# Thirty-two filler matmuls taken out ahead of the key products of a decoder layer

## The chip, the cores and the metric

The kernel runs on all eight cores of one Trainium2 chip. The chip has two dies, with cores 0 to 3 on one and 4 to 7 on the other. The metric is the device time of one execution in microseconds (us), which is that of the slowest core. The cores exchange nothing, so each runs at its own pace from its first load to its last store.

## What is computed

One decoder layer over x of shape (2, 256, 512), with a context of shape (2, 512, 512), in float32:

```python
x = _layernorm(x + self_attention(x))      # 32 heads of 16, causal, q, k, v and output projections with biases
x = _layernorm(x + cross_attention(x, ctx))  # one head; the context, Q and K are RMS-normalised
x = _layernorm(x + ffn(x))                 # gate, up and down products on values rounded to 8 bits, SiLU
```

The change touches only the start of the self-attention, `k = x @ Wk.T + bk`.

## The kernel before

Each core computes 64 rows of the output. Four cores share a batch element, and each of them computes all 256 keys and values of that element for itself, so no core waits for another. All work is written out by hand, engine by engine, with semaphores between the engines; an engine runs its instructions in the order in which they stand.

TensorE (the function that begins at line 202) starts by waiting for `zeros`, a one-column tile that VectorE clears at line 676. It then issues fillers: `keep_busy` (L204 to L207) multiplies a 128x128 operand of zeros by 256 columns of zeros, in bf16, into a bank that nobody reads. After 32 of them come the keys. The key matrix is computed in four blocks of 128 features, and each block is a sum over four chunks `k` of the 512 input features. The first two blocks go chunk by chunk as the loads `first0` to `first3` arrive (L337 to L342). Each of these loads holds one chunk of x and half a chunk of the key weights. One product of 128x256 is two MATMUL instructions in the trace, since the operands are float32: the eight products of the first two blocks are 16 instructions. The other two blocks need the load `rest` (L343 to L345). Then come the queries from `wq` (L346 to L349, helper L310) and the values from `wv` (L350 on, helper L238), with the scores (L231) between them.

The loads go through two queues, `first0` and `first2` through SyncE's, followed by `small`, `rest`, `wq`, `wv`, the context and the later weights in that order (L180 to L196), `first1` and `first3` through ScalarE's (L528). None of them waits for compute. ScalarE copies the finished key blocks to SBUF and adds the bias (L487 to L489). `keep_busy` is called seven more times later in the program (L420, L433, L435, L438, L454, L457 and L468), and these calls all stay.

The start of TensorE's program, which sets the order of the work around the change:

```python
            pe.wait_ge(done["zeros"], 1)
            keep_busy(START_BUSY, busy_bank)
            for k in range(KC):
                pe.wait_ge(loaded[f"first{k}"], 16)
                for c in range(2):
                    ins = key_product(c, k)
```

Of the kernel before, what the change touches and what calls it, by code (L numbers as in the profile page):

```python
# [36 lines left out]
ATT_SCALE = HD ** -0.5  # L37


START_BUSY, SOFTMAX_BUSY, NORM_BUSY, QUANT_BUSY, INNER_BUSY = 32, 10, 22, 6, 14  # L40


COLUMNS = 8
# [11 lines left out]
def decoder_core(nc, a, out):  # L55
    pe, act, dve, pool = nc.tensor, nc.scalar, nc.vector, nc.gpsimd

    with ExitStack() as ctx:
# [66 lines left out]
        probt_bank, av_bank, busy_bank = bank[4:6], bank[7], bank[6]  # L125
# [76 lines left out]
        def _(_pe):  # L202

            def keep_busy(times, dst):  # L204
                for _ in range(times):
                    pe.matmul(dst[:, 0:2 * P], zeros[:].to_broadcast([P, P]), zeros[:].to_broadcast([P, 2 * P]),  # L206
                              start=True, stop=True)  # L207
# [125 lines left out]
                ins.then_inc(done["stats_both"], 1)  # L333

            pe.wait_ge(done["zeros"], 1)
            keep_busy(START_BUSY, busy_bank)
            for k in range(KC):  # L337
                pe.wait_ge(loaded[f"first{k}"], 16)
                for c in range(2):
# [579 lines left out]
```

## Time and profile before

| | us |
|---|---|
| median of three runs (range) | 97.14 (96.4 to 97.25) |
| the profiled execution | 97.77 |
| its span, from the first to the last instruction of the slowest core | 96.0 |
| spans of the eight cores | 93.6 to 96.0 |
| TensorE busy, share of the span | 86.2 (90%) |
| VectorE, ScalarE, GpSimd busy | 40.4, 32.3, 23.5 |

The profiled execution is 0.63 us above the median, and 1.8 us of it lie outside the span. The page describes core 3, the slowest. TensorE is the engine with the most work, and matmuls overlap their predecessors, so that a busy share of 90% is not an engine at its peak. The row PEclk of the page is the clock that TensorE was granted, in tenths of its full 2.4 GHz, for 40 equal slices of the span; at a granted clock of 0.50 it runs at 1.2 GHz. What a filler costs, what the first products wait for, and which load comes last is read from the order of TensorE's instructions and the landings of the loads.

### The profile page before, as it was taken

The numbers are of one execution on the slowest core, as the hardware profiler recorded it, in microseconds if no ns is written. First come the engines' busy times: TensorE is split into PE (matmuls) and PEld (weight loads), VectorE is DVE, ScalarE is ACT, GpSimd is POOL, SyncE is SP. The second block draws the span as 40 slices with busy tenths as digits, with TensorE's granted clock in tenths as the row PEclk, the third lists the DMA queues.
The fourth block names the chain that finished last, engine by engine and source line by source line (L and its number), as shares of the span: only waits on it lengthen the run. The fifth ranks groups of instructions, "written<-read, shape, count | busy, mean of one in ns | idle before, by whom it ended". The sixth has DMA issues, their size and how long they took to land.

```text
span 96.0 us, 1342 instructions; the slowest of 8 cores (93.6 to 96.0 us)
## 1 busy us (share of the span) xinstructions
PE 86.2 (90%) x495; PEld 57.4 (60%) x495; DVE 40.4 (42%) x125; ACT 32.3 (34%) x89; POOL 23.5 (24%) x35
## 2 busy tenths in 40 slices
PE   6999599999999589999999999999968999698840
PEld 4788386443534378688776668645536687386430
DVE  0000000227537545998073792835122147847231
ACT  3200311006699998246262202402543020241020
POOL 6400000000000999500909999300000000000000
PEclk9999988888888885688888888888888888888885
DMA  0999999999999999972000000000000000000001
GB/s 23 256 225 290 314 352 294 328 367 293 310 345 334 304 184 104 155 154 64 0 0 0 0 0 0 0 0 0 7 0 0 0 0 0 0 7 0 0 0 55
DMA packets 2886, 11.43 MB, mean 119 GB/s; under 512 B 320, under 2 KB 704, under 8 KB 1984
## 3 DMA queue, kind: packets, MB, share of 16 engines
q1 hardware_dynamic: 2592, 10.82, 40.1%
q10 hardware_dynamic: 288, 0.52, 2.0%
q8 instruction: 4, 0.07, 0.3%
q14 instruction: 2, 0.02, 0.1%
HBM read 11.21 MB, written 0.13 MB: 118 GB/s over the span
## 4 chain that ended last, share of the span: by engine, by line
PE 73%; DMA 10%; ACT 8%; DVE 4%; issue 2%; SPq 1%; DVEq 0%; ACTq 0%
PE bank L302 14%; PE bank L310 12%; DMA rest_sb<-rest 10%; PE bank L206 8%; PE bank L238 7%; PE bank L210 5%; PE bank L268 4%; PE bank L282 4%; ACT probs_sb L494 4%; PE bank L231 3%; PE bank L255 3%; PE bank L430 2%; PE bank L451 2%; PE bank L332 2%; SPq L178 1%
## 5 line engine op out<-in xcount | busy, mean ns | idle before, releaser
L206 PE MATMUL bank<-zeros_sb 128*128 128x256 bf16 x100 | 15.9, 324 | 0.9 <-DVE zeros_sb L676 0.9
L302 PE MATMUL bank<-fn_hl_sb,xwk_hl_sb 128*128 128x512 f32 x48 | 14.5, 449 | 0.0
L206 PEld LDWEIGHTS bank<-zeros_sb 128*128 128x128 bf16 x100 | 11.3, 119 | 4.6 <-issue 1.1
L302 PEld LDWEIGHTS bank<-fn_hl_sb,xwk_hl_sb 128*128 128x128 f32 x48 | 9.9, 220 | 2.6 <-issue 1.1
L238 PE MATMUL bank<-wv_sb,first_sb 128*128 128x512 f32 x16 | 9.7, 728 | 0.0
L494 ACT ACTIVATE probs_sb<-probs_sb,neg_max_sb 128x128 f32<-128x128 f32 (+1 forms) x16 | 7.1, 443 | 7.1 <-DVE neg_max_sb L626 7.0
L829 POOL TENSOR_SCALAR diag_sb<-ident_sb,ctx_rms_sb 128x128 f32<-128x128 f32 x4 | 2.4, 604 | 27.6 <-ACT ctx_rms_sb L482 27.6
L626 DVE CUSTOM_DVE_ANT_0 probs_sb<-bank,small_sb 128x128 f32<-128x128 f32 (+1 forms) x16 | 4.8, 355 | 5.8 <-PE bank L231 5.8
L282 PE MATMUL bank<-diag_sb,ctx_rows_sb 128*128 128x128 f32 x32 | 5.5, 336 | 1.5 <-POOL diag_sb L829 1.2
L838 POOL TENSOR_TENSOR fn_sb<-fn_sb,fnw_rows_sb 128x512 f32<-128x512 f32 x4 | 4.6, 1186 | 8.5 <-ACT fn_sb L485 8.5
L282 PEld LDWEIGHTS bank<-diag_sb,ctx_rows_sb 128*128 128x128 f32 x32 | 4.8, 235 | 2.2 <-POOL diag_sb L829 1.4
L485 ACT ACTIVATE k_t_sb<-bank,small_sb 128x256 f32<-128x256 f32 x4 | 1.8, 472 | 11.6 <-PE bank L210 11.6
L843 POOL TENSOR_TENSOR gu_sb<-gu_sb,s_gu_rows_sb 128x512 f32<-128x512 f32 x4 | 5.5, 1404 | 0.0
L210 PE MATMUL bank<-first_sb,rest_sb 128*128 128x256 f32 x16 | 4.5, 443 | 1.1 <-DMA rest_sb<-rest 1.1
L832 POOL TENSOR_TENSOR xwk_hl_sb<-xwk_sb,xwk_hl_sb 128x512 fp32r<-128x512 f32 x4 | 5.2, 1321 | 0.2 <-ACT xwk_hl_sb L485 0.2
L481 ACT ACTIVATE st_sb<-st_sb 128x1 f32<-128x1 f32 x3 | 0.9, 295 | 12.9 <-DVE st_sb L672 12.9
L238 PEld LDWEIGHTS bank<-wv_sb,first_sb 128*128 128x128 f32 x16 | 3.1, 219 | 3.5 <-issue 3.0
L654 DVE TENSOR_SCALAR first_sb<-bank,small_sb,qkw_sb 128x512 f32<-128x512 f32 x4 | 3.2, 808 | 4.2 <-ACT k_sq_sb L522 3.4
L210 PEld LDWEIGHTS bank<-first_sb,rest_sb 128*128 128x128 f32 x16 | 3.5, 222 | 2.1 <-DMA rest_sb<-rest 1.5
L231 PEld LDWEIGHTS bank<-k_t_sb,q_heads_sb 64*128 64x128 f32 x32 | 2.5, 216 | 3.7 <-issue 3.7
L268 PE MATMUL bank<-probs_t_sb,v_sb 128*64 128x256 f32 (+1 forms) x32 | 4.5, 419 | 0.0
L522 ACT ACTIVATE k_sq_sb<-bank,small_sb 128x512 f32<-128x512 f32 x4 | 2.7, 687 | 5.2 <-PE bank L302 5.2
(149 smaller groups left out, 126.8 us busy)
## 6 DMA issues: line engine op xcount, KB each, us to landing
wq_sb<-wq SPq DMA_DIRECT2D x1, 1024.0 KB, 10.9
wv_sb<-wv SPq DMA_DIRECT2D x1, 1024.0 KB, 14.1
ctx_rows_sb<-ctx_rows SPq DMA_DIRECT2D x1, 1024.0 KB, 16.4
xwk_sb<-xwk SPq DMA_DIRECT2D x1, 1024.0 KB, 19.2
wo_sb<-wo SPq DMA_DIRECT2D x1, 1024.0 KB, 23.0
xwq_sb<-xwq SPq DMA_DIRECT2D x1, 1024.0 KB, 25.7
gu_sb<-w_gate_up SPq DMA_DIRECT2D x1, 1024.0 KB, 30.2
rows_sb<-rows SPq DMA_DIRECT2D x1, 704.0 KB, 20.9
```

What stands on the lines that cost most here:

```text
L206: pe.matmul(dst[:, 0:2 * P], zeros[:].to_broadcast([P, P]), zeros[:].to_broadcast([P, 2 * P]), start=True, stop=True)
L210: return pe.matmul(k_bank[c][:, 0:L], w_keys(k, c), x_t(k), start=(k == 0), stop=(k == KC - 1))
L231: ins = pe.matmul(s_bank[(2 * c + q) % 4][:, place], q_heads[r, c, kt].rearrange("p e i -> p (e i)"), k_t[r, c, 0:(P, L)[kt]], start=True, ...
L238: ins = pe.matmul(v_bank[t][:], x_t(k)[:, t * P:(t + 1) * P], wv[:, k], start=(k == 0), stop=(k == KC - 1))
L268: ins = pe.matmul(sums, v[:, k, n * QROWS:(n + 1) * QROWS], probs_t[:, n % 4, k * 2 * P:(k + 2) * P if k == 0 else 3 * P], start=(k == 0), ...
L282: ins = pe.matmul(x_bank[d % 2][:, block(s)], ctx_rows[:, s, block(d)], diag[:, s], start=True, stop=True)
L302: ins = pe.matmul(x_bank[f % 2][:], xwk_hl[:, s, k, block(f)], fn_hl[:, m, k], start=(i == 0), stop=(i == len(steps) - 1))
L310: ins = pe.matmul(dst[side(g), 0:F2], stationary, moving[:, half(g)], start=first_one, stop=last_one)
L494: ins = act.activation(probs[:, n, place], probs[:, n, place], ACT.Exp, scale=-1.0, bias=neg_max[:, n, kt:kt + 1], accum_out=den[:, n, kt: ...
L626: ins = dve.tensor_tensor_reduce(probs[:, n, place], s_bank[n % 4][:, place], small[:, m], scale=-1.0, scalar=LOWEST, op0=ALU.add, op1=ALU ...
L832: pool.tensor_tensor(xwk_hl[:, 1, k], xwk[:, k], f32(xwk_hl[:, 0, k]), ALU.subtract).then_inc(done["xwk_lo"], 1)
L843: pool.tensor_tensor(gu[:, k], gu[:, k], s_gu_rows[:], ALU.mult).then_inc(done["gu_scaled"], 1)
```

## The change

The call of `keep_busy` ahead of the keys is removed, and its count with it. The wait for `zeros` stays, and so do all other fillers, all loads and their order, and everything on the other engines.

```diff
-START_BUSY, SOFTMAX_BUSY, NORM_BUSY, QUANT_BUSY, INNER_BUSY = 32, 10, 22, 6, 14
+SOFTMAX_BUSY, NORM_BUSY, QUANT_BUSY, INNER_BUSY = 10, 22, 6, 14
...
             pe.wait_ge(done["zeros"], 1)
-            keep_busy(START_BUSY, busy_bank)
             for k in range(KC):
                 pe.wait_ge(loaded[f"first{k}"], 16)
                 for c in range(2):
```

## Rows read from the trace of the kernel before

**Rows 1.** Cores: span and mean granted TensorE clock, four of eight cores

```profile
core 0: 95.8 us, clock 0.822
core 3: 96.0 us, clock 0.817
core 4: 93.6 us, clock 0.836
core 5: 95.5 us, clock 0.824
```

**Rows 2.** Chain of work by line on core 3, the page's fourth part

```profile
PE bank L302 14%; PE bank L310 12%; DMA rest_sb<-rest 10%; PE bank L206 8%; PE bank L238 7%; PE bank L210 5%; PE bank L268 4%; PE bank L282 4%; ACT probs_sb L494 4%; PE bank L231 3%; PE bank L255 3%; PE bank L430 2%; PE bank L451 2%; PE bank L332 2%; SPq L178 1%
```

**Rows 3.** Chain of work, core 3, then core 0: issue, us to landing, load

```profile
2.07 9.14 DMA rest_sb<-rest
...
2.08 8.62 DMA rest_sb<-rest
```

**Rows 4.** Timeline of TensorE, core 3: start, us from first start to last end, instructions

```profile
0.91 5.79 PE L206 MATMUL bank<-zeros_sb 128*128 128x256 bf16 x32 [0.91 <-DVE zeros_sb L676]
6.54 3.62 PE L210 MATMUL bank<-first_sb 128*128 128x256 f32 x16
11.26 4.49 PE L210 MATMUL bank<-first_sb,rest_sb 128*128 128x256 f32 x16 [1.10 <-DMA rest_sb<-rest]
15.68 2.33 PE L310 MATMUL bank<-wq_sb,first_sb 128*64 128x256 f32 x16
17.94 1.34 PE L238 MATMUL bank<-wv_sb,first_sb 128*128 128x512 f32 x2
```

**Rows 5.** Timeline of TensorE, core 0

```profile
0.91 5.26 PE L206 MATMUL bank<-zeros_sb 128*128 128x256 bf16 x32 [0.91 <-DVE zeros_sb L676]
6.01 3.62 PE L210 MATMUL bank<-first_sb 128*128 128x256 f32 x16
10.75 4.49 PE L210 MATMUL bank<-first_sb,rest_sb 128*128 128x256 f32 x16 [1.12 <-DMA rest_sb<-rest]
```

**Rows 6.** Timeline of TensorE, core 5

```profile
6.12 3.95 PE L210 MATMUL bank<-first_sb 128*128 128x256 f32 x16
10.62 4.33 PE L210 MATMUL bank<-first_sb,rest_sb 128*128 128x256 f32 x16 [0.55 <-DMA rest_sb<-rest]
17.26 1.34 PE L238 MATMUL bank<-wv_sb,first_sb 128*128 128x512 f32 x2
```

**Rows 7.** Timeline of TensorE, core 2, whose fillers took longest

```profile
0.91 6.38 PE L206 MATMUL bank<-zeros_sb 128*128 128x256 bf16 x32 [0.91 <-DVE zeros_sb L676]
7.13 3.62 PE L210 MATMUL bank<-first_sb 128*128 128x256 f32 x16
10.58 4.20 PE L210 MATMUL bank<-first_sb,rest_sb 128*128 128x256 f32 x16
```

**Rows 8.** Timeline, core 3: issue of first_sb and of wv; then wv's landing

```profile
0.72 0.83 SPq L178 DMA_DIRECT2D first_sb<-first  x2
...
3.37 0.74 SPq L178 DMA_DIRECT2D wv_sb<-wv  x1
...
wv_sb<-wv SPq DMA_DIRECT2D x1, 1024.0 KB, 14.1
```

**Rows 9.** Groups by line, core 3, first 5.2 us: count, busy us, mean ns

```profile
L206 PE MATMUL bank<-zeros_sb 128*128 128x256 bf16 x21 | 4.6, 415 | 0.9 <-DVE zeros_sb L676 0.9
```

**Rows 10.** Page: granted clock in 40 slices of 2.4 us, core 3

```profile
PEclk9999988888888885688888888888888888888885
```

**Rows 11.** DMA issues before 0.8 us, SyncE's queue, core 0: KB, median us to landing

```profile
first_sb<-first SPq DMA_DIRECT2D x1, 256.0 KB, 4.9
```

**Rows 12.** The same for first0 on core 3

```profile
first_sb<-first SPq DMA_DIRECT2D x1, 256.0 KB, 4.2
```

**Rows 13.** The same for first0 on core 5

```profile
first_sb<-first SPq DMA_DIRECT2D x1, 256.0 KB, 5.3
```

**Rows 14.** Stretches of L282 on core 0: busy, instructions, granted clock

```profile
33.20:34.70 1.50, 1.35 (x8) 1.14 (x8) 0.81 1.03 291
34.90:36.90 2.00, 2.00 (x8) 1.78 (x8) 0.50 1.03 264
```

## What the change does to the time, predicted from these rows

> **What bounds the kernel now.** I read the spans of the cores first: the time is that of the slowest, and cores 0, 3 and 5 end within half a microsecond of each other at 95.5 to 96.0 us, while core 4 ends at 93.6 [rows 1]. So a delay counts only if it falls on one of the late cores, and each has to be worked out alone. The chain of work on core 3 then shows that the start is not bound by TensorE: the landing of `rest` holds 10% of the span by itself [rows 2], and the chain enters TensorE only when `rest` is there, at 2.07 + 9.14 = 11.21 us [rows 3]. The timeline of TensorE says the same from the other side. Core 3 ends the first key products and sits idle for 1.10 us until the products that need `rest` start at 11.26 [rows 4]; core 0 sits idle for 1.12 [rows 5], core 5 for 0.55 [rows 6]. Core 2, one of the early ones, goes from fillers to keys to the rest with no such gap [rows 7]. From `rest` on, nothing gives slack to a late TensorE: on core 3 `wv` landed at 3.37 + 14.1 = 17.47 us [rows 8] and its first product started at 17.94, behind other products [rows 4]. What is lost before `rest` and not covered by waiting for it goes through to the end, since the later stages hang on one another.
>
> **What is removed.** 32 fillers, from 0.91 us to the first key product at 6.54 on core 3, 6.01 on core 0 and 7.13 on core 2 [rows 4, 5, 7]. In the first 5.2 us 21 of them had started on core 3 [rows 9], so one took (5.2 - 0.91) / 20 = 0.21 us; the other 11 took the 1.34 us that were left, 0.12 each. That is TensorE at its lower level of 1.2 GHz, and then at 2.4 GHz: the clock came up near the end of the fillers. With 0.107 us for a filler at the full clock (half of 0.214), 32 take 3.42 us, and whatever the fillers took beyond this is half of the time at the lower level. The slow stretch x is then twice the excess: core 0, (6.01 - 0.91 - 3.42) x 2 = 3.4 us; core 3, (6.54 - 0.91 - 3.42) x 2 = 4.4; core 2, (7.13 - 0.91 - 3.42) x 2 = 5.6 [rows 4, 5, 7]. These are the shortest, a middle one and the longest of the eight. The page's row of granted clocks does not help here, since it prints nine tenths or more for these slices [rows 10]: nothing in it stands for the stretch before the first change of the clock.
>
> **What it moves.** Without fillers the first key product starts when `first0` has landed. The issue is at 0.72 us [rows 8], the landing 4.9 us later on core 0, 4.2 on core 3, 5.3 on core 5 [rows 11, 12, 13]. With the 0.05 us that passed between the landing of `rest` and its first product [rows 3, 4], the keys start at 5.67, 4.97 and 6.07, in place of 6.01, 6.54 and 6.12. So the fillers had held core 3's keys back by 1.6 us, core 0's by 0.3 and core 5's by nothing that counts. No queue changes place: SyncE's and ScalarE's loads wait for nothing on TensorE, and I count the landings as they were.
>
> **What it adds.** The eight products of the first two key blocks run at the lower level until the clock has come up. At the full clock they take 10.58 - 7.13 = 3.45 us from their first start to that of the next group [rows 7]. No row shows these products at 1.2 GHz. The nearest pair is that of L282 on core 0: eight float32 instructions took 1.35 us at a granted clock of 0.81 and 2.00 at 0.50 [rows 14], so the time goes almost with the clock. I take half speed, which costs half of x. The lower bound for x is the 3.4 us of core 0's fillers, the upper is that the products finish before the clock has come up, 3.45 more. My value is 4.4, the middle one, as the products keep TensorE as busy as the fillers did. End of the first group: start + 3.45 + x / 2.
>
> - Core 0: 5.67 + 3.45 + 2.2 = 11.32 us, where the next group started at 10.75: 0.57 late.
> - Core 3: 4.97 + 3.45 + 2.2 = 10.62, before `rest` at 11.21: nothing lost. The loss lies beside the 1.10 us of waiting and the 1.6 us by which the keys start earlier.
> - Core 5: 6.07 + 3.45 + 2.2 = 11.72 against 10.62: 1.10 late. Its `wv` products had begun at 17.26, about 0.05 after the query products were through at 17.21, so 1.05 arrives.
>
> Late next, on cores 0 and 5, are the keys from `rest`, then the queries, then `wv`, whose landing no longer covers anything. The spans become 95.8 + 0.57 = 96.4, 96.0 and 95.5 + 1.05 = 96.6 [rows 1]. The slowest core ends 0.6 us later, and it is another one than before. With x = 3.4 the same sums give 95.9, 96.0 and 96.1 (0.1 later); with x = 5.6 they give 97.0, 96.0 and 97.2 (1.2 later); with the whole group slow, 97.6, 96.0 and 97.8 (1.8 later). Early cores such as 4 have over 2 us to the slowest and don't count. Against the profiled execution, 97.77 us, the sum is 98.4; that execution is 0.63 above the median of the runs, so on their scale it is 97.14 + 0.6 = 97.7.
>
> **The clock after that.** Core 3's keys from `rest` took 4.49 us where the first group took 3.62 [rows 4], and the page's clock row falls from nine to eight tenths in the same place [rows 10]. This drop to 0.81 is a second change of the clock, some 5 us after key products began at full speed. If it waits for products at full speed, it comes later when they start slowly. Each microsecond by which it is late gives back 1 - 3.62 / 4.49 = 0.19 us on a core that isn't waiting; the whole group from `rest` gives at most 0.87. If it comes at the same time, it gives nothing. I take nothing in the sum, as the group from `rest` begins only after 11 us on all three cores, and keep the gain as a rival.
>
> The Trainium skill (TensorE: Matmul & The Clock Gate, Part 1, Seeing it yourself) says that a die is held at 13/16 of the clock by a peak-current limit soon after a third of its cores starts dense matmuls, and that operands of all zeros don't trip it. The trace agrees with the level, 0.81 [rows 14]; by that rule the time would be that of the third rival below.
>
> **Rivals.**
>
> 1. *Slower than before by over 1%: the clock stays low through most or all of the first group on a core with late loads.* Place: the eight products of L337 to L342 on cores such as 0 and 5. Price: up to 1.8 us, 98.9. It decides from x = 5.2 us on core 5 (95.5 + 6.07 + 3.45 + 2.6 - 10.62 - 0.05 = 97.0, 0.97 above 96.0) or x = 5.6 on core 0. For it: one of eight stretches was 5.6, the lateness is that of the worst core, and several cores have their own x. Against it: seven of eight stretches were shorter, and two have to meet, a long x and a late `first0`. The same page (Part 1, What's actually happening) puts the ramp at under 1% of a typical span. That would be under 0.96 us here; the sums above can pass it.
> 2. *All of it hidden.* Where x is near 3.4, or the late core is one like core 3 whose `rest` comes last, the wait for `rest` swallows the loss. Price: about nothing, 97.1. For it: 1.1 us of idle time on cores 0 and 3 [rows 4, 5]. Against it: core 5 has half of that and `first0` later still [rows 6, 13].
> 3. *The drop to 0.81 comes later and pays back.* If the group from `rest` runs at the full clock, core 3 reaches `wv` 0.87 us sooner and is stopped there by its landing: 17.47 + 0.05 against 17.94, a gain of 0.4. Cores 0 and 5 come out at 96.4 - 0.9 = 95.5 and 96.6 - 0.9 = 95.7. Slowest 95.7, 0.3 sooner: 96.8. For over 1% the full clock would have to last some 3 us past the start of `wv`, beyond 20 us. For it: the fillers' zeros did not bring the drop on, with over 1 us of them at full speed on core 3. Against it: the real products start earlier too, at half speed, and may bring it on at the same time.
>
> **How the numbers follow.** About 1%, or 0.97 us, is what a measurement of this kernel can tell from no change. Forecast, a loss of 0.2 to 0.97 us on a late core: 0.42, at 97.7. Slow first group (1): 0.35. Hidden (2): 0.11. Later drop (3): 0.12, of which half is over 1%. Hence faster 0.06, same 0.42 + 0.11 + 0.06 = 0.59, slower 0.35. The range reaches to the gain of rival 3, 96.8, with 0.1 for the scatter of runs, and up to nearly all of the slow first group: 96.7 to 98.8. The forecast's own range is 97.3 to 98.1.
>
> **What would show it.** In the profile of the changed kernel: the first instruction of L210 stands 0.05 us behind the landing of `first0`, at 4 to 6 us. The first instructions of the group start 0.43 us apart, and 0.22 after the clock has come up, 3.4 to 5.6 us after the first. Cores with an early `first0` still meet `rest` without loss, cores with a late one have no wait at `rest` left and start its products 0.5 to 1.1 us later than its landing. The clock of 0.81 starts at 10.6 to 11.6 us as before; if it starts at 13 or later, rival 3 is at work. From the queries on, all durations are unchanged.
>
> The prediction fails if the clock comes up much sooner than it did after the fillers, if it takes the whole first group on the late cores, or if loads land at other times once TensorE reads no zeros. It also rests on which core is slow: the stretch at 0.50 in the middle [rows 14] lengthens whichever core it hits, and another draw of it would hide or add a loss on core 5.

## The result and the profile after

The changed kernel took 93.01 us (median of four executions, 92.5 to 93.3), the kernel before 97.19 (96.4 to 97.91); the ratio is 0.955, with an interval of 0.946 to 0.964. That is faster by 4.5%, and outside the range that was predicted.

The clock explains it. The spans and mean granted clocks of the cores after, which answer to [rows 1]:

```profile
core 0: 89.7 us, clock 0.981
...
core 2: 88.0 us, clock 1.000
core 3: 90.8 us, clock 0.981
core 4: 90.2 us, clock 0.962
core 5: 89.1 us, clock 0.969
```

The means were 0.82 to 0.84 on all eight cores before and are 0.96 to 1.00 after. The page's row of granted clocks, which answers to [rows 10], shows where:

```profile
PEclk9999999999999985999999999999999999999999
```

The fall to 0.81 near 11 us is not later, it is absent, to the end of the kernel. What is left below full speed is one stretch at half clock, in the slices from 32 to 36 us. In the kernel before, the fall sits here (stretches of core 3: length, busy times, then granted clock, DMA share and GB/s):

```profile
10.50:11.00 0.50, 0.00 (x0) 0.00 (x0) 0.00 (x0) 0.19 (x1) 0.00 (x0) 1.00 0.83 279
11.00:11.50 0.50, 0.24 (x1) 0.24 (x2) 0.00 (x0) 0.00 (x0) 0.00 (x0) 0.88 1.07 344
11.50:12.00 0.50, 0.50 (x3) 0.42 (x3) 0.00 (x0) 0.00 (x0) 0.00 (x0) 0.81 0.83 328
```

That is 4.7 us after the first key product at 6.54. The start of core 3 after, from the timeline of TensorE, which answers to [rows 4]:

```profile
6.54 6.75 PE L210 MATMUL bank<-first_sb 128*128 128x256 f32 x16 [6.54 <-DMA first_sb<-first]
13.12 3.62 PE L210 MATMUL bank<-first_sb,rest_sb 128*128 128x256 f32 x16
16.67 1.95 PE L310 MATMUL bank<-wq_sb,first_sb 128*64 128x256 f32 x16
18.55 1.12 PE L238 MATMUL bank<-wv_sb,first_sb 128*128 128x512 f32 x2
```

`first0` landed later in this execution (0.72 + 5.7 = 6.4 us), the first group took 6.75 us in place of 3.62, and the products of `rest` started at 13.12 in place of 11.26, 1.86 late and without a wait. But these products now take 3.62 us in place of 4.49 and the queries 1.95 in place of 2.33. That gives back 1.25 of the 1.86: the first `wv` product is 0.61 late, 18.55 against 17.94. From there on everything that TensorE bounds is shorter, and the span ends 5.2 us sooner (90.8 against 96.0). Two groups of the page, before and then after (count, busy us, mean ns of one, idle before):

```profile
L238 PE MATMUL bank<-wv_sb,first_sb 128*128 128x512 f32 x16 | 9.7, 728 | 0.0
```

```profile
L238 PE MATMUL bank<-wv_sb,first_sb 128*128 128x512 f32 x16 | 8.1, 618 | 0.0
```

The chain of work by engine, before and then after:

```profile
PE 73%; DMA 10%; ACT 8%; DVE 4%; issue 2%; SPq 1%; DVEq 0%; ACTq 0%
```

```profile
PE 59%; DVE 15%; ACT 10%; DMA 6%; issue 4%; POOL 3%; DVEq 0%; ACTq 0%
```

More of the chain no longer goes with TensorE's clock. With the slow start and the stretch at half clock, this fits a clock 1.23 times as fast (1.00 against 0.81) that gave 4.5% and no more; what each of the three took was not measured apart.

Executions of the kernel before differ, too: most later ones, on two other chips, were without the fall, at 91.7 to 94.5 us, as fast as the changed kernel. Ratios below leave out executions in which some cores stood at a lower clock than the rest; in the first comparison the kernel before, by its times of 96.4 us and more, had none without the fall.

### The profile page after: what moved, and what is told of

It reads as the page before. It is cut to its first block, busy times and chain, and to the rows that moved or that the text cites. A ratio compares the mean times of both kernels' runs of the same rounds, so it can differ in the third digit from the quotient of the medians.

```text
span 90.8 us, 1279 instructions; the slowest of 8 cores (88.0 to 90.8 us)
## 1 busy us (share of the span) xinstructions
PE 73.3 (81%) x463; PEld 50.1 (55%) x463; DVE 40.3 (44%) x125; ACT 32.5 (36%) x89; POOL 23.4 (26%) x35
## 4 chain that ended last, share of the span: by engine, by line
PE 59%; DVE 15%; ACT 10%; DMA 6%; issue 4%; POOL 3%; DVEq 0%; ACTq 0%
PE bank L210 11%; PE bank L302 9%; PE bank L310 9%; PE bank L282 6%; DMA first_sb<-first 6%; PE bank L238 4%; PE bank L206 4%; ACT probs_sb L493 3%; POOL diag_sb L828 3%; DVE x_sb L657 2%; PE bank L429 2%; PE bank L450 2%; PE bank L231 2%; PE bank L268 2%; PE bank L332 2%
## 5 line engine op out<-in xcount | busy, mean ns | idle before, releaser
L302 PE MATMUL bank<-fn_hl_sb,xwk_hl_sb 128*128 128x512 f32 x48 | 13.0, 409 | 0.0
L210 PE MATMUL bank<-first_sb 128*128 128x256 f32 x16 | 6.7, 614 | 6.5 <-DMA first_sb<-first 6.5
L302 PEld LDWEIGHTS bank<-fn_hl_sb,xwk_hl_sb 128*128 128x128 f32 x48 | 8.5, 189 | 2.5 <-issue 0.6
L210 PEld LDWEIGHTS bank<-first_sb 128*128 128x128 f32 x16 | 5.1, 329 | 7.7 <-issue 6.5
L206 PE MATMUL bank<-zeros_sb 128*128 128x256 bf16 x68 | 8.8, 274 | 0.0
L282 PE MATMUL bank<-diag_sb,ctx_rows_sb 128*128 128x128 f32 x32 | 5.8, 354 | 3.0 <-POOL diag_sb L828 2.3
L238 PE MATMUL bank<-wv_sb,first_sb 128*128 128x512 f32 x16 | 8.1, 618 | 0.0
L206 PEld LDWEIGHTS bank<-zeros_sb 128*128 128x128 bf16 x68 | 6.5, 104 | 1.6 <-issue 0.9
L282 PEld LDWEIGHTS bank<-diag_sb,ctx_rows_sb 128*128 128x128 f32 x32 | 5.4, 258 | 3.5 <-POOL diag_sb L828 2.6
L684 DVE COPY q_rows_sb<-bank 128x128 f32<-128x128 f32 x2 | 0.5, 286 | 9.3 <-PE bank L310 9.3
L238 PEld LDWEIGHTS bank<-wv_sb,first_sb 128*128 128x128 f32 x16 | 2.6, 189 | 2.8 <-issue 2.8
```

The source lines that it names most:

```text
L210: return pe.matmul(k_bank[c][:, 0:L], w_keys(k, c), x_t(k), start=(k == 0), stop=(k == KC - 1))
L238: ins = pe.matmul(v_bank[t][:], x_t(k)[:, t * P:(t + 1) * P], wv[:, k], start=(k == 0), stop=(k == KC - 1))
L282: ins = pe.matmul(x_bank[d % 2][:, block(s)], ctx_rows[:, s, block(d)], diag[:, s], start=True, stop=True)
L302: ins = pe.matmul(x_bank[f % 2][:], xwk_hl[:, s, k, block(f)], fn_hl[:, m, k], start=(i == 0), stop=(i == len(steps) - 1))
```

## Experiments

**Fewer and more fillers, fillers long before, fillers in between.** Real products are here those on the layer's data, as against products on zeros. Theory A was that the fall comes from real products that begin at full clock; theory B that it comes from the amount of TensorE work from 0.9 us on. `f16` and `f64` set the count:

```diff
-START_BUSY, SOFTMAX_BUSY, NORM_BUSY, QUANT_BUSY, INNER_BUSY = 32, 10, 22, 6, 14
+START_BUSY, SOFTMAX_BUSY, NORM_BUSY, QUANT_BUSY, INNER_BUSY = 16, 10, 22, 6, 14
```

> 16 fillers in place of 32. Theory A (the step): the clock falls to 0.81 because float32 products of real data begin with TensorE already at 2.4 GHz, within a microsecond on all cores. 16 fillers end at 0.91 + 16 x 0.21 = 4.3 us, before the clock has come up on most cores, so the products begin at 1.2 GHz: no fall, mean clock 0.95 or more, 92 to 93.5 us. Theory B (the amount): the fall comes from TensorE being busy from 0.9 us on, fillers counted. Then it comes here too, since TensorE is as busy as before from 0.9 us on: mean clock 0.83, 96 to 98 us.

> 64 fillers in place of 32. The key products begin near 10 us, at full clock and with all their loads landed. Theory A: the clock falls 4 to 5 us after the first key product, as before, which is at 14 to 15 us; about 99 us (the first group ends at 13.5 in place of 11.2). Theory B: the fall stays at 10.6 to 11.6 us or comes sooner, since there is as much TensorE work up to there or more; about 99.5 us.

`f32_idle` puts a wait behind the 32 fillers, and `ramp` puts fillers behind each of the first eight key products:

```diff
             keep_busy(START_BUSY, busy_bank)
+            pe.wait_ge(loaded["wq"], 16)
```

```diff
                     if k == KC - 1:
                         ins.then_inc(done["k_summed"], 1)
+                    keep_busy(4, busy_bank)
```

> All 32 fillers stay, and the first key product waits for the load of wq, which lands at 13.1 to 14.1 us. TensorE is idle for some 7 us, long enough for the clock to go back to 1.2 GHz. Theory A: the products begin at the lower level, so there is no fall to 0.81: mean clock 0.95 or more and about 98 us (the first group ends near 19 us, 6 later than without fillers). Theory B: the fillers have done their part, the clock falls to 0.81 and stays there: about 104 us.

> 32 fillers ahead of the keys, and 4 more behind each of the first eight key products, so that real products hold TensorE for half of the time in the first 7 us of them, at full clock. Theory A: the step is half as high; no fall or a later one: with no fall about 94 us. Theory B: as much TensorE work as before, the fall at 10.6 to 11.6 us: about 99 us (the first group ends at 13.4 us in place of 11.2).

Measured: 92.7, 94.24, 100.3 and 94.55 us, with no fall on any core of the four. That speaks against theory B: as much or more TensorE work from 0.9 us on brought no fall. Each kernel ran once here; the counts below add twelve executions with 64 fillers, none with the fall. Theory A missed with `f64`: its products begin at full clock and nothing follows. Stretches of `f64` on core 0, fillers, then keys, then what follows:

```profile
6.50:10.70 4.20, 4.20 (x39) 3.72 (x38) 0.16 (x1) 0.00 (x0) 0.00 (x0) 1.00 0.88 281
10.70:17.70 7.00, 7.00 (x34) 5.92 (x32) 0.00 (x0) 1.31 (x3) 0.00 (x0) 1.00 1.01 330
17.70:25.00 7.30, 7.30 (x41) 3.58 (x42) 2.82 (x14) 2.10 (x8) 0.00 (x0) 1.00 1.01 337
```

So TensorE can run dense on real data at full clock, on all cores, without a fall: the mean clocks of `f64` are 0.96 to 1.00. The kernel before, beside these four, took 96.58 us and showed something new: cores 0 to 3 had mean clocks of 0.83, cores 4 to 7 of 0.96 to 0.98. The fall is no property of the program alone; it hits some cores in some executions. From here on I count executions.

The time of `f32_idle` was 2 us above the 98 expected. The clock went down again while TensorE waited, as was expected of it, and the keys started at half speed (core 0):

```profile
8.90:13.20 4.30, 0.00 (x0) 0.00 (x0) 0.00 (x0) 0.00 (x0) 0.00 (x0) 0.50 1.01 301
13.20:19.10 5.90, 5.88 (x14) 4.71 (x15) 0.00 (x0) 0.00 (x0) 0.00 (x0) 0.50 0.99 326
```

**The fall takes pairs of cores, and it depends on the data.** Theory C: TensorE goes from little work to much at one stroke, when the clock comes up and real products begin within some 2 us of each other. Theory D: chance, whatever the fillers. `f24` and `f40` have 24 and 40 fillers. `zkeys` is the kernel before with all key products on a tile of zeros:

```diff
-                return pe.matmul(k_bank[c][:, 0:L], w_keys(k, c), x_t(k), start=(k == 0), stop=(k == KC - 1))
+                return pe.matmul(k_bank[c][:, 0:L], zeros_f[:, 0:P], zeros_f[:], start=(k == 0), stop=(k == KC - 1))
```

> 24 fillers. The runs so far showed that 16 and 64 fillers bring no fall to 0.81 on either die, and a run of the kernel before had it on one die and not on the other. Theory C (two steps at once): the fall hits a die when the clock comes up and the real products begin within about 2 us of each other on its cores, so that little current becomes much at one stroke. 24 fillers end at 5.2 to 6 us, close to when the clock comes up (4.1 to 6.5): the fall on some dies, times spread between 92.5 and 97. Theory D (a chance state of the chip that no count of fillers decides): falls as often as in the kernel before in the same call.

> 40 fillers, so that the keys begin at 6.9 to 8 us, 1.4 to 3 us after the clock has come up. Theory C: the two steps lie further apart than in the kernel before, so the fall becomes rarer: 93 us without it (the first group ends near 11 us on all cores, as before), 97.5 with it. Theory D: falls as often as in the kernel before.

> The kernel before with 32 fillers, but all 16 key products read a tile of zeros instead of x and the key weights, so the keys are the bias alone; count, shape and waits of the products are the same. Theory C, where current counts: no real data until the queries near 15 us, some 10 us after the clock has come up, so no fall: mean clock 0.95 or more, about 92 us. If the fall comes from the instructions and their timing, whatever the data: the fall near 11 us as before, mean clock 0.83, 97 us.

Measured: `f24` 97.3 us (96.67 to 97.69), with the fall in all four executions; `f40` 92.5 to 97.06, in two of five; `zkeys` 92.76 (92.57 to 92.93), in none of four. The kernel before had it in five of six. The order of `f24`, the kernel before and `f40` is that of theory C, with too few executions to rule out D. The spans and clocks of `f24`:

```profile
core 0: 94.0 us, clock 0.835
core 1: 95.8 us, clock 0.823
core 2: 88.6 us, clock 0.999
core 3: 89.7 us, clock 0.962
core 4: 89.8 us, clock 0.969
core 5: 88.3 us, clock 1.000
core 6: 95.0 us, clock 0.822
core 7: 95.1 us, clock 0.833
```

Cores 0 and 1 fell together, and 6 and 7; the four in between kept their clock. In all executions whose clocks were taken the fall hit both cores of such a pair or neither, and never half a pair. It also comes to both at nearly the same time. In the profile of the kernel before, it is at 11.39 us on core 2 and at 11.19 on core 3, though their first key products started at 7.13 and 6.54 (stretches of core 2, then of core 3):

```profile
11.00:11.38 0.38, 0.38 (x3) 0.34 (x2) 0.00 (x0) 0.28 (x1) 0.00 (x0) 1.00 1.01 388
11.40:11.80 0.40, 0.40 (x3) 0.33 (x3) 0.00 (x0) 0.00 (x0) 0.00 (x0) 0.81 0.81 266
...
11.00:11.18 0.18, 0.00 (x0) 0.00 (x0) 0.00 (x0) 0.00 (x0) 0.00 (x0) 1.00 0.91 319
11.20:11.60 0.40, 0.34 (x1) 0.34 (x2) 0.00 (x0) 0.00 (x0) 0.00 (x0) 0.81 1.13 369
```

The five other pairs that fell in the profiles of the kernel before and of `f24` are 0.2 us apart, too, each core counted from its own start.

`zkeys` keeps count, shape, order and waits of TensorE's instructions. What differs is the data of the key products, so that its keys are the bias alone, and one clear of the new tile on VectorE, which makes the fillers start at 1.18 us in place of 0.91. Chance alone would put all five falls of these ten executions on the kernel before in one case of 42. So the data matter: instructions and their timing alone don't bring the fall.

A stretch of `zkeys` on core 7, where the products of `rest` and the queries run:

```profile
10.00:15.00 5.00, 4.69 (x23) 3.45 (x23) 0.00 (x0) 1.69 (x4) 0.00 (x0) 1.00 0.98 301
```

The stretches of `f24` date the fall, first on core 7, then on core 1:

```profile
6.20:10.50 4.30, 3.55 (x17) 2.75 (x15) 0.16 (x1) 0.84 (x2) 0.00 (x0) 1.00 0.90 262
10.50:15.00 4.50, 3.88 (x15) 3.33 (x16) 0.00 (x0) 0.48 (x1) 0.00 (x0) 0.81 1.01 337
...
10.70:15.30 4.60, 4.60 (x26) 3.62 (x28) 0.00 (x0) 0.95 (x2) 0.00 (x0) 1.00 0.99 306
15.40:20.00 4.60, 3.38 (x14) 1.32 (x10) 1.10 (x4) 0.00 (x0) 0.00 (x0) 0.81 0.98 342
```

And the timeline of core 7 and of core 1:

```profile
6.01 3.74 PE L210 MATMUL bank<-first_sb 128*128 128x256 f32 x16
...
5.36 3.86 PE L210 MATMUL bank<-first_sb 128*128 128x256 f32 x16
10.64 3.72 PE L210 MATMUL bank<-first_sb,rest_sb 128*128 128x256 f32 x16 [1.42 <-DMA rest_sb<-rest]
```

On core 7 the fall stands 4.5 us behind the first key product, as in the kernel before. On core 1 it comes at 15.3, which is 4.7 us behind the products of `rest`, and these began after a wait of 1.42 us, long after the clock had come up. This distance speaks for the second start as what brought it, and against theory C in its narrow form. It is not shown: the first key product, 10 us ahead, could have brought it on with a longer delay.

The Trainium skill (TensorE: Matmul & The Clock Gate, Part 1, Seeing it yourself) says that zeros don't trip the peak-current limit; `zkeys` agrees, none of four against five of six. The same section of the Trainium skill says that a whole die is taken down once a third core of it, three of its four, runs dense matmuls. The measurements differ and decide: pairs fall here, and the changed kernel runs dense on eight cores at mean clocks of 0.96 to 1.00 to its end.

**Without fillers, but real products as the clock comes up; and the same start later.** `zfirst` is the changed kernel with its first eight key products on zeros, which makes half of its keys the bias alone; `late24` is `f24` with its fillers held back until `rest` is there:

```diff
+                w, m = (zeros_f[:, 0:P], zeros_f[:]) if c < 2 else (w_keys(k, c), x_t(k))
-                return pe.matmul(k_bank[c][:, 0:L], w_keys(k, c), x_t(k), start=(k == 0), stop=(k == KC - 1))
+                return pe.matmul(k_bank[c][:, 0:L], w, m, start=(k == 0), stop=(k == KC - 1))
```

```diff
+            pe.wait_ge(loaded["rest"], 16)
             keep_busy(START_BUSY, busy_bank)
```

> The changed kernel again, unaltered, beside the others on this chip. So far the fall to 0.81 took pairs of cores (0 and 1, 2 and 3, and so on) and not the whole chip: in 15 of 32 pairs of eight executions of the kernel before, in 8 of 16 with 24 fillers, 3 of 20 with 40, and in none of 16 of the changed kernel. Theory C (the clock comes up and real products begin within about 2 us): none again, 92.5 to 93.3 us. Theory D (chance of the chip): as many as in the kernel before in this call.

> The changed kernel, without fillers, but the first eight key products read zeros, so half of the keys are the bias alone. They run from 4 to 11 us at 1.2 GHz at first, and the clock comes up at 8 to 13 us, just as the first real products (those of rest) begin at 10 to 13 us. Theory C: the steps coincide again, though there is no filler: falls in some pairs, up to 97 us, the clock going to 0.81 some 4.5 us after these products begin, at 14 to 18 us. Theory F (only the first microseconds of an execution are open to the fall): none, 93 us.

> 24 fillers that start only when rest has landed, near 10 us, and the keys after them, near 15 us, with the clock coming up at 13.5 to 16. The start of with 24 fillers (falls in 8 of 16 pairs), moved 9 us later; all of the kernel ends some 6 us later for it. Theory C: falls in about half of the pairs, clock to 0.81 near 20 us, about 103 us where it falls and 98 to 99 where not. Theory F: none, 98 to 99 us.

> 64 fillers again, for a count. The clock comes up at 3.5 to 7 us, the real products begin at 9.3 to 10.9, 4 us or more later. Theory C: none in 16 pairs, about 94.3 us. Theory B (the amount of work) or D (chance): falls in as many pairs as in the kernel before, near half.

Measured on a second chip, where the kernel before had the fall in 4 of 15 executions only. `after_same`: 93.24 us (92.56 to 93.97), none of ten. `zfirst`: 93.03 to 96.27, two of five. `late24`: 99.33 to 105.69, two of five, though in 2 of 20 pairs and not in the half of them that was expected. `f64b`: 93.55, none of six. Theory F, that only the first microseconds are open to it, is wrong: `late24` falls with products that begin at 15 us. And the call of `keep_busy` ahead of the keys is not needed: in `zfirst` eight key products on zeros stand in its place, ahead of the first real ones. Only the changed kernel, with or without fillers later on, starts its real products with nothing on zeros ahead of them. When it falls in `zfirst` and `late24` was not seen, as the profiled executions were ones without it.

The same comparison gives the other half of the answer. Against the executions of the kernel before that have no fall, the changed kernel is *slower* here: 1.0065 (1.0022 to 1.0108), some 0.6 us.

**Counting on one chip.** 24 fillers against 64, and `zfirst` again:

> 24 fillers again, as a measure of how open this chip is to the fall to 0.81 (four of four executions had it in 8 of 16 pairs of cores on the chip where the kernel before had it in nearly every execution). Theory C (the clock comes up within about 2 us of the start of the real products): more falls than in any other kernel of this call. If falls depend on the chip and not on the timing: about as many as with 64 fillers.

> 64 fillers, counted beside 24 on one chip. The clock comes up at 3.5 to 7 us, the real products begin at 9.3 to 10.9. Theory C: no fall, or far fewer than with 24. If real products that begin at 2.4 GHz are enough, however long the clock has been up: as many falls as with 24.

> No fillers, the first eight key products read zeros (half of the keys are the bias alone), so that the first real products begin about when the clock comes up: again for a count. Two of 20 pairs fell in the run before this one, on a chip with 5 of 60 in the kernel before. Theory C: falls in some executions, though there is no filler. If fillers themselves are needed: none, as in the changed kernel.

Measured on a third chip: `f24b` three of ten (92.34 to 97.79), `f64c` none of six (93.58 to 94.68), `zfirst_b` one of twelve (91.6 to 97.21), the kernel before 5 of 29. Executions with a fall in at least one pair, of all executions whose clocks were taken:

| kernel | first chip | second | third |
|---|---|---|---|
| before, 32 fillers | 6 of 7 | 4 of 15 | 9 of 51 |
| 24 fillers | 4 of 4 | | 3 of 10 |
| 40 fillers | 2 of 5 | | |
| 64 fillers | 0 of 1 | 0 of 6 | 0 of 6 |
| 32 fillers, keys on zeros | 0 of 4 | | |
| 24 fillers, 10 us later | | 2 of 5 | |
| no fillers, half of the keys on zeros | | 2 of 5 | 1 of 12 |
| after, no fillers | | 0 of 10 | 0 of 13 |
| after, fillers near 31 us | 0 of 4 | | 1 of 22 |

To these come the first comparison, with none in four executions of the changed kernel and the fall on all cores in the profiled one of the kernel before, and one execution each of `f16`, `f32_idle` and `ramp`, with none. Where the fall came, the kernel before took 96.4 us or more; where it didn't, 94.6 or less. How often it comes is a matter of the chip: the kernel before had it in 6 of 7 on one and in 13 of 66 on the two others. It goes with the kernel, too: 64 fillers and the changed kernel never had it. For the changed kernel the counts are none of four beside four of four in the first comparison (by their times), none of ten beside 4 of 15, and none of 13 beside 9 of 51. By chance alone these would come once in 70, in 9 and in 9 such draws; each could be luck, all three together hardly.

**Fillers where the changed kernel goes to half clock.** The timeline of the changed kernel on core 3 shows why it does:

```profile
29.91 0.87 PE L255 MATMUL bank<-ident_sb,probs_sb 128*128 128x128 f32 x6
33.12 3.72 PE L282 MATMUL bank<-diag_sb,ctx_rows_sb 128*128 128x128 f32 x16 [2.33 <-POOL diag_sb L828]
```

TensorE waits 2.33 us for GpSimd's scaled diagonals, where it had waited 1.15 in the kernel before (the next line): it is through the work ahead of them 1.8 us sooner, and ScalarE, whose square sums they need, only 0.6.

```profile
33.71 1.35 PE L282 MATMUL bank<-diag_sb,ctx_rows_sb 128*128 128x128 f32 x8 [1.15 <-POOL diag_sb L829]
```

After, the clock is at 0.50 from 33.2 us, and the 16 instructions of L282 take 3.72 us. Seven of eight cores had such a stretch. `after_gap` fills the wait:

```diff
             turn_probs(1)
+            pe.wait_ge(done["masked"], QUADS)
+            keep_busy(18, bank[1])
             turn_context(0)
```

> The changed kernel with 18 fillers where TensorE waits 2.3 us for the scaled diagonals (L828) near 31 us; on seven of eight cores the clock went to 0.50 for 3.4 us just there, and the 16 instructions of L282 took 3.7 us in place of 2.3. If the idle time brings that stretch on, it disappears and the slowest core ends 1 to 1.5 us sooner, 91.5 to 92 us. If the fillers bring the fall to 0.81 (theory B in a late form), 95 us or more. If another wait ends last there, no change, 93 us.

> The changed kernel with 18 fillers in the wait near 31 us, again, for its ratio against undisturbed executions of the kernel before. 92.2 us was measured where the changed kernel has 92.5 to 93.4: no fall in any pair, and 0.3 to 1% faster than executions of the kernel before that have no fall.

> The changed kernel beside its version with fillers near 31 us, on one chip. No fall to 0.81 in any pair. Against executions of the kernel before without a fall it is about 0.6% slower, as in the earlier call: the start at 1.2 GHz is not quite hidden.

> The changed kernel with 18 fillers in the wait near 31 us. If the stretch at 0.50 there was on the path of the slowest core, 0.3 to 0.9 us sooner than the changed kernel in the same call, and no fall in any pair. If something else ended last, the same as the changed kernel within 0.2 us.

Measured: 92.22, 92.42 and 92.48 us; `after_c`, the changed kernel beside the last of them, 93.06. The stretch at half clock is gone (core 0 of `after_gap_b`, timeline):

```profile
29.63 2.19 PE L206 MATMUL bank<-zeros_sb 128*128 128x256 bf16 x18 [0.47 <-DVE neg_max_sb L627]
31.66 1.06 PE L282 MATMUL bank<-diag_sb,ctx_rows_sb 128*128 128x128 f32 x8
33.17 1.16 PE L282 MATMUL bank<-diag_sb,ctx_rows_sb 128*128 128x128 f32 x8 [0.45 <-ACT v_sb L486]
```

By the medians of 12 and 13 executions it is 0.6 us sooner than the changed kernel (93.06 - 92.48), and it is level with undisturbed executions of the kernel before, 1.0018 (0.9967 to 1.0069) and 0.998 (0.9925 to 1.0034). The 0.3 to 1% ahead of the kernel before that was expected of `after_gap_b` did not come. It is the best of these kernels by its medians, though the intervals of the two ratios to the kernel before overlap. The expectation that it never falls missed once: one of its 26 executions took 97.3 us, with cores 6 and 7 at 0.84, where the changed kernel has none in 27. That execution was not the profiled one, but its mean clock dates the fall. A core of 95.4 us at 1.00 and then at 0.81 (13/16) has the mean 0.841 if it falls near 14.5 us, by estimate; with one stretch of 3.4 us at half clock, the most that a core has before its last product in the three profiles of this kernel, near 20. Both lie ahead of the 18 fillers near 30 us, and up to them the kernel is the changed one. So the start without fillers can bring on the fall, too, once in these 53 executions. `after_c` came out at 1.0045 (0.999 to 1.0101) of the kernel before without a fall, in line with the 1.0065 above though its interval reaches no change.

## Why the prediction was wrong

**What bounds the start: right, on other cores than those of the sum.** The load of `rest`, and not TensorE, holds the start on some cores; with `first0` later still, TensorE does. After, two cores wait 0.6 us for `rest` and six not at all, and the latest, core 3, starts on `rest` only at 13.12. The landings were not "as they were": `first0` came 1.7 us sooner on core 0 and 2.1 sooner on core 5, the two that were to lose, and 1.5 later on core 3, which was to lose nothing.

**The first products at half speed: right as a mechanism, short in size.** The products begin some 0.1 to 0.2 us behind `first0`, at 4 to 6.5 us. The slow stretch x was taken as 4.4 us, the middle of the fillers' 3.4 to 5.6. The eight first groups after took 5.20 to 6.75 us where 3.62 is the full-speed time; twice the excess is 3.2 to 6.3, and five of eight lie at 5.5 to 6.3 (5.80 and 5.84 us give 4.4). The first rival was to decide from 5.2 on a late core, so its condition was met; its price was more than made up by the absent fall. On core 3:

x = 2 x (6.75 - 3.62) = 6.3 us.

**The sum of it: right where it can be seen.** 0.6 us was forecast as the cost of the cold start. Where no fall is in play, 0.65% and 0.45% were measured, 0.6 and 0.4 us of 93, the second with an interval that reaches no change. The Trainium skill (TensorE: Matmul & The Clock Gate, Part 1, What's actually happening) puts the ramp at under 1% of a typical kernel span, and both agree. The total contains more than was counted, a longer x and a second half-speed stretch near 33 us on more cores (seven in place of three; filling it is worth 0.6 us). So the agreement of the total is partly luck.

**"I take nothing in the sum", on the fall of the clock to 0.81: the step that failed.** The prediction took the fall for a thing that happens in every execution, at the same time or some microseconds later, and asked only when. It read that from one profiled execution, in which all four pairs of cores had fallen. It is an event that the start of the real products can bring on, in some executions, pair by pair; the changed kernel's start did not bring it on in 27 executions, and with fillers near 31 us behind it in 25 of 26. A pair that falls costs its execution about 4 us, as it holds to the end.

**Rival 3: the right side and the right price per microsecond, with a fall that was late where it was absent.** It named the later fall, the price of 0.19 us per microsecond and a reason that the runs leave open (the slow start); that zeros did not bring it on agrees with `zkeys`. It was then held to 0.3 us, since the full clock was to last through the group from `rest` only and core 3 would be stopped by `wv`, and only half of its 0.12 was given to more than 1%. Waits for `wv` did come, on five of eight cores, up to 1.29 us. What was missed is that they stop the gain only up to 18 us, and that a fall which never comes gives back over the whole of the kernel that TensorE bounds. How much that paid was a matter of the chip: beside executions of the kernel before that have no fall, the same edit gained nothing. The condition was even in the text, "the full clock would have to last some 3 us past the start of `wv`"; it came back after each stretch at half clock and lasted to the end. "From the queries on, all durations are unchanged" fell with it.

**What is open.** The runs show that the data of the first real products matter (`zkeys`), that fillers as such don't bring the fall (`f64`), and how often each start had it. They don't show what in the start brings it on. Theory C fits 24, 32, 40 and 64 fillers in this order on the first chip, but the second start of `f24`'s core 1 speaks against its narrow form, and none of six with 64 fillers beside three of ten with 24 may be chance. Nor was it tried why pairs fall together, or whether the changed kernel is spared because its products begin at half speed or because its cores come to full speed at different times: the programs of all cores are the same, and their starts could not be shifted against one another.

## What to carry to other kernels

Before a stage is priced at a clock of 0.81, look at the clock of every core in several executions: if some pairs keep 1.00, the loss is an event that another start may make rarer, and it was worth 4 us of 97 here where the cold start that went with its absence cost about 0.5. Fillers that bring TensorE to full speed just ahead of its first real products can cost more than they save; the same fillers in a wait in the middle gave 0.6 us. A kernel timed on one chip alone can show a gain of 4.5% or a loss of 0.6% from the same edit, by how open that chip is to the fall.

## What was not expected of the hardware

- The fall to 0.81 takes cores 0 and 1, 2 and 3, 4 and 5, or 6 and 7 together, 4.3 to 5.3 us after a start of real products in the two profiled executions that have it (on `f24`'s cores 0 and 1 the second start, on `rest`), on the two cores 0.2 us apart, and then stays to the end of the kernel, apart from stretches at 0.50.
- It never came where all key products read zeros (none of four, beside five of six), with TensorE's instructions the same.
- Chips differ: the kernel before fell in 6 of 7 executions on one, in 4 of 15 and 9 of 51 on two others.
- In the first profiled execution of the changed kernel, float32 products of all eight cores ran at a granted clock of 1.00 from 13 us to the end, apart from one stretch at 0.50 near 32 us on each of seven cores.
